# One hybrid layer on one Trainium2 core: how the recurrence gets its copies and diagonal matrices of B, and which engine drives which state

## The chip, the cores and the metric

The kernel runs on one core of a Trainium2 chip, in fp32 throughout. The metric is the device time of one execution in microseconds (us): the median of three runs, 1244.84 us before the change (1244.52 to 1244.94). The engines of the core are TensorE (PE; its weight loads are listed as PEld), VectorE (DVE), ScalarE (ACT), GpSimd (POOL) and SyncE (SP), which here only issues transfers (DMAs). Each runs its own list of instructions in order; they meet through semaphores.

## The reference, cut to what matters

The input x has 32 sequences of 256 tokens with 128 channels. Four layers follow each other, each with a layer norm ahead and a residual add behind: linear attention, a gated feed-forward layer ("ffn1"), a state-space recurrence ("mamba"), and the same feed-forward layer again ("ffn2"). The change lies in the recurrence alone, which computes, for each sequence, 256 inner channels d and 16 states n:

```python
xc = silu(causal_conv4(x @ W_in[:, :256]) + conv_b);  z = x @ W_in[:, 256:]
B_ssm  = (xc @ W_xproj)[..., 16:]              # [b, t, 16], used as B and as C
delta  = softplus(xc @ W_dt + b_dt)
deltaA = exp(delta[..., None] * A);  dx = delta * xc
s_t = deltaA_t * s_{t-1} + dx_t[:, :, None] * B_t[:, None, :]     # the recurrence
y_t = einsum('bdn,bn->bd', s_t, B_t) + Dp * x_t
out = (y * silu(z)) @ W_out
```

## The kernel before

**Units.** A unit is two sequences, 512 tokens, laid along the free dimension with 128 channels on the partitions; there are 16 units. The recurrence of a unit has 16 steps, k = 0 to 15 (`NI`): the half h = k // 8 of the 256 inner channels, times a pair j = k % 8 of the 16 states. In each step a pair of states (128 x 1024 elements) is *driven* (the product dx * B for two states), *scanned* (two DVE scans of 512 elements along time, with the decay factors that ACT writes into three PSUM buffers), and then taken to the output y.

**Two ways to y.** For 12 steps (`READS`, k = 2 to 7 and 10 to 15) POOL multiplies the scanned pair by B (a *read*), and PE adds it to `ps_y` by eight matmuls with the identity (`total`). For the other four steps, two groups of four states (`LIFTED` = (0, 8), so k = 0, 1 and k = 8, 9, the *turned passes*), PE transposes the scanned states (`lift`), ACT copies them out of PSUM (`copy_lift`), and PE multiplies them by diagonal matrices of B (`multiply`, 128 x 32 blocks of `b_diag`). So that a block of 128 columns holds four states by 32 tokens, the four states of such a group lie interleaved, with the state as the fastest index (`quad` and `pair`).

**Who drives.** POOL drives k = 0, 1, 4, 5, 8, 9 and 12 (`POOL_DRIVES`), from `dx` in SBUF; DVE drives the other nine, from a copy of dx that ACT puts into PSUM (`ps_dx`). Both orders are written out by hand: `POOL_PLAN` says at which step of its loop POOL issues which drive (at 14 the two of the next unit), and DVE drives two steps ahead of its scan. POOL also does `take_dx` (dx = delta * xc, 128 x 1024), the four small operations of the layer norm (`gpsimd_rstd`: variance + epsilon, minus the mean, the power -0.5, the shift) and `mask_b`.

**Buffers and B.** `states` has eight slots of one pair, used by k % 8, and `await_slot` makes a drive wait until the pair eight steps back is out of its slot. When ACT has copied B of the next unit from PSUM into `b_t` (16 x 512, `take_b`, at step 4), SP's `spread_b` stores it to DRAM (L876, 32 KB), waits for that, and loads it back: broadcast over the 128 partitions into `b_all` (L882, four chunks of four states, 1 MB each, two full buffers), and into `b_diag` (L886, four transfers for the one group, every fourth partition each). `mask_b` (L909) then zeroes on POOL what is off the diagonal.

**Elsewhere.** On PE the steps of the next units' projections and convolution (`transpose`, `z_matrix`, `conv`, `b_matrix`, `dt_matrix`, `sum_delta`) are placed by hand among `total`, `lift` and `multiply`; ACT has its own such order. DVE computes the norm's statistics of unit u + 2 after step 3 and multiplies y by the gate (`take_y`) at steps 4 and 12.

Of the kernel before, what the change touches and what calls it, by code (L numbers as in the profile page):

```python
# [11 lines left out]
P = 128  # L12
# [3 lines left out]
UC = SU * SEQ  # L16
# [4 lines left out]
DI = 2  # L21
# [76 lines left out]
class Front:  # L98
# [37 lines left out]
    def gpsimd_rstd(self, pool, u):  # L136
# [13 lines left out]
                                ALU.mult).then_inc(self.shift_ready, 1)  # L150

# [602 lines left out]
def mamba_layer(nc, layer, x_res, consts, weights, b_dram):  # L754
# [6 lines left out]
    ND, NSC = 3, 8  # L761
# [13 lines left out]
    POOL_DRIVES = (0, 1, 4, 5, 8, 9, 12)  # L775
    POOL_PLAN = {0: (4,), 1: (5,), 6: (8, 9), 8: (12,), 14: (NI, NI + 1)}
# [10 lines left out]
    with ExitStack() as ctx:  # L787
# [15 lines left out]
        same_t = m.sb("same_t", [P, TB])  # L803
# [4 lines left out]
        b_all = m.sb("b_all", [P, 2, NS, UC])  # L808
# [5 lines left out]
        states = m.sb("states", [P, NSC, GS, UC])  # L814
# [11 lines left out]
        lifted, lift_copied, multiplied, diag_loaded, diag_ready = (  # L826
            m.sem(n) for n in ("lifted", "lift_copied", "multiplied", "diag_loaded", "diag_ready"))

        b_t_ready, b_saved = m.sem("b_t_ready"), m.sem("b_saved")
# [12 lines left out]
        def await_slot(eng, u, k):  # L842

            v, j = (u, k - NSC) if k >= NSC else (u - 1, k + NI - NSC)
            if v < 0:
                return
            assert (j in QUAD_OF) == (k in QUAD_OF)
            if j in QUAD_OF:
                eng.wait_ge(lifted, lifts_to(v, j))
            else:  # L850
                eng.wait_ge(summed, reads_to(v, j))

        def quad(k):

            k0 = k % NSC // 2 * 2
            return states[:, k0:k0 + 2].rearrange("p a g c -> p (a g c)")

        def pair(k):

            if k not in QUAD_OF:  # L860
                return states[:, k % NSC]
            return quad(k).rearrange("p (t a g) -> p a g t", a=2, g=GS)[:, k % 2]

        def blocks(ap):

            return ap.rearrange("p (b t) -> p b t", t=TB)

        @block.sync
        def _(sp):
            def spread_b(u):  # L870
# [4 lines left out]
                after(sp, diag_loaded, 16 * QN * NG * u)  # L875
                sp.dma_start(b_dram[u % 2], b_t[:]).then_inc(b_saved, 16)  # L876
                sp.wait_ge(b_saved, 16 * (u + 1))
                if u >= 2:
                    sp.wait_ge(read_out, reads_to(u - 2, NI - 1))
                    sp.wait_ge(multiplied, NQ * TU * (u - 1))  # L880
# [565 lines left out]
```

## Time and profile before

| | |
|---|---|
| median of 3 runs | 1244.84 us (1244.52 to 1244.94) |
| the profiled execution | 1245.28 us, its span 1243.5 us |
| DVE busy | 1124.5 us (90%) |
| POOL busy | 1100.7 us (89%) |
| PE busy / weight loads | 1031.8 us (83%) / 723.9 us |
| ACT busy | 872.2 us (70%) |
| recurrence layer | from 332.8 us (POOL's first memset) to about 1170 us |

A busy share is the time in which an engine has an instruction under way. "Idle before, releaser" names what the engine had waited for when the idle time ended. In a timeline, instructions of one kind that follow each other are merged (x2, x6), so the time from one start to the next is what one of them takes of its engine, a little less than its listed duration, because they overlap at their ends.

### The profile page before, as it was taken

The numbers are of one execution on the slowest core, as the hardware profiler recorded it, in microseconds if no ns is written. First come the engines' busy times: TensorE is split into PE (matmuls) and PEld (weight loads), VectorE is DVE, ScalarE is ACT, GpSimd is POOL, SyncE is SP. The second block draws the span as 40 slices with busy tenths as digits, with TensorE's granted clock in tenths as the row PEclk, the third lists the DMA queues.
The fourth block names the chain that finished last, engine by engine and source line by source line (L and its number), as shares of the span: only waits on it lengthen the run. The fifth ranks groups of instructions, "written<-read, shape, count | busy, mean of one in ns | idle before, by whom it ended". The sixth has DMA issues, their size and how long they took to land. (4 is left out here: it accounts for less than half of the span.)

```text
span 1243.5 us, 19916 instructions
## 1 busy us (share of the span) xinstructions
PE 1031.8 (83%) x6336; PEld 723.9 (58%) x6336; DVE 1124.5 (90%) x1644; ACT 872.2 (70%) x1573; POOL 1100.7 (89%) x803
## 2 busy tenths in 40 slices
PE   5999899959787888888888888788888887876698
PEld 3666666747544554655655646556566465554466
DVE  4999999979719999999999999999999999999688
ACT  3444444439559788788887887888878878875495
POOL 5888888759538999999999999999999999999696
PEclk9999999969879899999899999998999999987999
DMA  5000000000033032031230330312303203020002
GB/s 189 1 1 0 0 0 0 1 1 2 1 145 145 1 145 113 33 146 41 105 145 1 146 116 30 145 36 111 145 1 146 114 32 145 27 120 1 1 35 102
DMA packets 17911, 82.99 MB, mean 67 GB/s; under 512 B 3872, under 2 KB 4640, under 8 KB 9504
## 3 DMA queue, kind: packets, MB, share of 16 engines
q1 hardware_dynamic: 17824, 81.90, 16.8%
q8 instruction: 46, 0.75, 0.3%
q14 instruction: 41, 0.34, 0.1%
HBM read 77.17 MB, written 4.72 MB: 66 GB/s over the span
## 5 line engine op out<-in xcount | busy, mean ns | idle before, releaser
L976 DVE TENSOR_TENSOR_SCAN mamba_states<-mamba_decay,mamba_states 128x512 f32<-128x512 f32 x512 | 587.2, 1204 | 24.9 <-ACT mamba_decay L1283 22.1
L924 POOL TENSOR_TENSOR mamba_states<-mamba_states,mamba_b_all 128x1024 f32<-128x1024 f32 x192 | 451.7, 2372 | 13.0 <-DVE mamba_states L976 13.0
L1283 ACT ACTIVATE mamba_decay<-mamba_delta,mamba_a_neg 128x510 f32<-128x510 f32 x512 | 345.4, 687 | 94.3 <-DVE mamba_states L976 94.0
L918 POOL TENSOR_TENSOR mamba_states<-mamba_dx,mamba_b_all 128x1024 f32<-128x1024 f32 x112 | 264.5, 2383 | 0.1
L1009 PE MATMUL mamba_ps_y<-ident,mamba_states 128*128 128x128 f32 x1536 | 220.7, 292 | 20.8 <-POOL mamba_states L924 20.7
L1009 PEld LDWEIGHTS mamba_ps_y<-ident,mamba_states 128*128 128x128 f32 x1536 | 185.0, 150 | 82.2 <-issue 46.3
L964 DVE TENSOR_TENSOR mamba_states<-mamba_ps_dx,mamba_b_all 128x1024 f32<-128x1024 f32 x144 | 173.2, 1203 | 27.7 <-ACT mamba_ps_dx L1264 27.7
L625 PE MATMUL att_ps_sum<-att_kv,att_triangle 128*128 128x288 f32 x512 | 142.2, 410 | 18.0 <-POOL att_kv L495 17.2
L495 POOL TENSOR_TENSOR att_kv<-att_qk,att_v_one 128x1152 f32<-128x1152 f32 x64 | 137.7, 2172 | 9.0 <-DVE att_qk L538 7.6
L625 PEld LDWEIGHTS att_ps_sum<-att_kv,att_triangle 128*128 128x128 f32 x512 | 91.4, 191 | 49.6 <-POOL att_kv L495 21.6
L1275 ACT COPY mamba_lifted_st<-mamba_ps_st 128x512 f32<-128x512 f32 x128 | 74.7, 584 | 53.6 <-PE mamba_ps_st L1083 53.6
L1083 PE MATMUL mamba_ps_st<-ident,mamba_states 128*128 128x128 f32 x512 | 79.6, 279 | 32.1 <-ACT mamba_lifted_st L1275 32.1
L556 DVE TENSOR_REDUCE att_num_den<-att_prod 128x144 f32<-128x1152 f32 x64 | 91.0, 1422 | 12.2 <-ACT att_prod L719 11.1
L547 DVE TENSOR_TENSOR att_prod<-att_ps_sum,att_qk 128x576 f32<-128x576 f32 x128 | 94.4, 738 | 5.4 <-PE att_ps_sum L625 5.3
L1083 PEld LDWEIGHTS mamba_ps_st<-ident,mamba_states 128*128 128x128 f32 x512 | 58.7, 142 | 61.3 <-issue 58.8
L377 ACT ACTIVATE ffn_xn<-x_res,ffn_shift,ffn_rstd 128x128 f32<-128x128 f32 x128 | 52.6, 484 | 17.6 <-POOL ffn_shift L247 17.6
L1006 PE MATMUL mamba_ps_t<-mamba_xt,conv_w 128*128 128x512 f32 x128 | 60.0, 611 | 5.8 <-ACT mamba_z_gate L1215 5.8
L1106 PE MATMUL mamba_bank_b<-ident,mamba_y_gated 128*128 128x128 f32 x128 | 22.8, 308 | 49.0 <-ACT mamba_delta L1255 48.2
L158 ACT ACTIVATE att_xn<-x_res,att_shift,att_rstd 128x128 f32 (+1 forms) x64 | 26.4, 482 | 50.0 <-POOL att_shift L149 50.0
L1006 PE MATMUL mamba_bank_b<-mamba_xt,conv_w 128*128 128x512 f32 x128 | 59.9, 592 | 0.0
L902 POOL TENSOR_TENSOR mamba_dx<-mamba_delta,mamba_xc 128x1024 f32<-128x1024 f32 x16 | 38.1, 2378 | 23.4 <-ACT mamba_delta L1255 23.4
L1009 PE MATMUL mamba_ps_y<-mamba_lifted_st,mamba_b_diag 128*32 128x128 f32 x1024 | 55.0, 287 | 2.1 <-ACT mamba_lifted_st L1275 1.8
(141 smaller groups left out, 1846.0 us busy)
## 6 DMA issues: line engine op xcount, KB each, us to landing
mamba_b_all<-b_rows SPq DMA_DIRECT2D x64, 1024.0 KB, 8.4
mamba_b_diag<-b_rows SPq DMA_DIRECT2D x64, 64.0 KB, 9.9
out_x<-x_res SPq DMA_DIRECT2D x16, 256.0 KB, 2.0
x_res<-in_x SPq DMA_DIRECT2D x1, 3584.0 KB, 13.4
x_res<-in_x SPq DMA_DIRECT2D x1, 512.0 KB, 4.0
conv_w<-in_conv_w SPq DMA_DIRECT2D x1, 512.0 KB, 4.3
b_rows<-mamba_b_t SPq DMA_DIRECT2D x16, 32.0 KB, 1.6
w_in<-in_W_in SPq DMA_DIRECT2D x1, 256.0 KB, 9.3
```

The costliest lines, as they stand in the source:

```text
L495: nc.gpsimd.tensor_tensor(kv[:, s, t], k.broadcast_to([P, H, HE, HD]), v.broadcast_to([P, H, HE, HD]), ALU.mult).then_inc(kv_ready, 1)
L547: nc.vector.tensor_tensor(out, sums, q.unsqueeze(3).broadcast_to([P, NBK, HB, HE, HD]), ALU.mult).then_inc(prod_ready, 1)
L556: nc.vector.tensor_reduce(num_den[:, t], prod[:, t, :, :, 0:HD + t], AX_X, ALU.add).then_inc(reduced, 1)
L625: op = nc.tensor.matmul(ps_sum[:, n % 2, b, 0:BC], triangle[:], kv[:, s, t, h:h + HB].rearrange("p h e d -> p (h e d)"), start=True, stop= ...
L918: nc.gpsimd.tensor_tensor(pair(k), dx[:, u % 2, h, :].unsqueeze(1).broadcast_to([P, GS, UC]), b_all[:, u % 2, GS * j:GS * (j + 1), :], ALU ...
L924: nc.gpsimd.tensor_tensor(states[:, k % NSC], states[:, k % NSC], b_all[:, u % 2, GS * j:GS * (j + 1), :], ALU.mult).then_inc(read_out, 1)
L964: nc.vector.tensor_tensor(pair(k), ps_dx[:].unsqueeze(1).broadcast_to([P, GS, UC]), b_all[:, u % 2, GS * j:GS * (j + 1), :], ALU.mult).the ...
L976: nc.vector.tensor_tensor_scan(flat, decay[:, n % ND].rearrange("p s t -> p (s t)"), flat, 0.0, ALU.mult, ALU.add).then_inc(scanned, 1)
L1006: return nc.tensor.matmul(out, lhsT, rhs, start=start, stop=stop)
L1009: return nc.tensor.matmul(out, lhsT, rhs, start=start, stop=stop, is_transpose=turned, skip_group_check=True)
L1083: op = nc.tensor.transpose(ps_st[:, b * P:(b + 1) * P], quad(k)[:, c0:c0 + P], consts["ident"][:])
L1283: nc.scalar.activation(decay[:, n % ND, :, 1:SEQ], seqs(delta[:, u % 2, h, :])[:, :, 1:SEQ], ACT.Exp, scale=a_neg[:, h, GS * j + g:GS * j ...
```

## The change

In the recurrence layer, and in it alone:

- `mask_b` and `same_t` go. SP now writes B of the group element by element onto the diagonals of a region of DRAM that was zeroed at the start (`diag_dram`), and loads the finished matrices into `b_diag` (256 KB, contiguous).
- Chunk 0 of B comes from a second small region, `quad_dram`, in which SP has stored the first four rows of B interleaved, the state fastest. POOL drives all four states of a turned pass in one operation of 2048 elements, instead of two of 1024.
- POOL drives k = 13 as well; DVE has eight drives left.
- The variance + epsilon and the shift are computed by DVE (`vector_var` after step 4, `vector_shift` after step 7); POOL keeps the power.
- `states` is split into six slots for pairs and two for groups of four; `b_all` is a ring of five chunks (40 KB per partition where there were 64), and each chunk waits for the reads of the chunk whose slot it takes.
- On PE, `sum_delta(u + 1, 1)` moves from step 9 to 8, `transpose(u + 2)` from 11 to 10, `z_matrix(u + 2, 0)` from 13 to 14.

```diff
-    POOL_DRIVES = (0, 1, 4, 5, 8, 9, 12)
-    POOL_PLAN = {0: (4,), 1: (5,), 6: (8, 9), 8: (12,), 14: (NI, NI + 1)}
+    POOL_DRIVES = (0, 1, 4, 5, 8, 9, 12, 13)
+    POOL_PLAN = {0: (4,), 1: (5,), 6: (8,), 8: (12,), 9: (13,), 13: (NI,)}
...
+            def load_chunk(u, c):
+                g = u * CHUNKS + c - NBC
+                if g >= 0:
+                    v, d = divmod(g, CHUNKS)
+                    k = NJ + (d + 1) * CN // GS - 1
+                    sp.wait_ge(scanned, (v * NI + k + 1) * GS)
+                    sp.wait_ge(read_out, reads_to(v, k))
+                slot = b_all[:, (u * CHUNKS + c) % NBC]
+                if c == 0:
+                    sp.dma_start(slot.rearrange("p r c -> p (r c)"),
+                                 quad_dram[u % 2].partition_broadcast(P)).then_inc(b_chunk[c], 16)
+                else:
+                    sp.dma_start(slot, b_dram[u % 2, c * CN:(c + 1) * CN, :].partition_broadcast(P)).then_inc(
+                        b_chunk[c], 16)
...
+                sp.dma_start(quad_dram[u % 2].rearrange("(t r) -> r t", r=QN), b_t[0:QN, :],
+                             allow_slow_non_contiguous=True).then_inc(quad_saved, 16)
                 sp.dma_start(b_dram[u % 2], b_t[:]).then_inc(b_saved, 16)
+                sp.wait_ge(quad_saved, 16 * (u + 1))
+                load_chunk(u, 0)
                 sp.wait_ge(b_saved, 16 * (u + 1))
...
                 for i, g in enumerate(GROUPS):
...
+                    diagonal = diag_dram[u % 2, i].rearrange("(l x) -> l x", l=TB)[:, 0:QN * UC]
+                    sp.dma_start(diagonal.rearrange("l (r b t) -> l r b t", r=QN, t=TB)[:, :, :, 0],
+                                 b_dram[u % 2, QN * g:QN * (g + 1), :].rearrange("r (b l) -> l r b", l=TB),
+                                 allow_slow_non_contiguous=True).then_inc(diag_stored, 16)
+                if u == 0:
+                    for c in range(1, CHUNKS):
+                        load_chunk(u, c)
+                sp.wait_ge(diag_stored, 16 * NG * (u + 1))
+                after(sp, multiplied, NQ * TU * (u - 1))
+                for i in range(NG):
+                    sp.dma_start(b_diag[:, u % 2, i, :],
+                                 diag_dram[u % 2, i, 0:P * UC].rearrange("(p c) -> p c", p=P)).then_inc(diag_loaded, 16)
+                if u > 0:
+                    for c in range(1, CHUNKS):
+                        load_chunk(u, c)
...
-                nc.gpsimd.tensor_tensor(pair(k), dx[:, u % 2, h, :].unsqueeze(1).broadcast_to([P, GS, UC]),
-                                        b_all[:, u % 2, GS * j:GS * (j + 1), :], ALU.mult).then_inc(pool_driven, 1)
+                if k in QUAD_OF:
+                    rows = b_all[:, u * CHUNKS % NBC].rearrange("p r c -> p (r c)")
+                    nc.gpsimd.tensor_tensor(quad(u, k).rearrange("p (t r) -> p t r", r=QN),
+                                            dx[:, u % 2, h, :].unsqueeze(2).broadcast_to([P, UC, QN]),
+                                            rows.rearrange("p (t r) -> p t r", r=QN),
+                                            ALU.mult).then_inc(pool_driven, 2)
+                else:
+                    nc.gpsimd.tensor_tensor(pair(u, k), dx[:, u % 2, h, :].unsqueeze(1).broadcast_to([P, GS, UC]),
+                                            b_rows(u, j), ALU.mult).then_inc(pool_driven, 1)
...
+                    if k == 4 and u + 2 < NU:
+                        front.vector_var(dve, u + 2)
+                    if k == 7 and u + 2 < NU:
+                        front.vector_shift(dve, u + 2)
```

## Rows read from the trace of the kernel before

**Rows 1.** Page: busy us (share of the span) of each engine
```profile
PE 1031.8 (83%) x6336; PEld 723.9 (58%) x6336; DVE 1124.5 (90%) x1644; ACT 872.2 (70%) x1573; POOL 1100.7 (89%) x803
```

**Rows 2.** Windows: us, busy (x instructions) of PE, PEld, DVE, ACT, POOL; clock, DMA, GB/s
```profile
455.50:1102.80 647.30, 548.78 (x3695) 371.97 (x3695) 627.63 (x668) 529.97 (x880) 640.17 (x323) 0.96 0.23 91
738.00:740.00 2.00, 2.00 (x15) 1.50 (x12) 1.07 (x1) 1.97 (x4) 2.00 (x2) 1.00 0.98 393
```

**Rows 3.** Timeline of POOL, start and length in us, from unit 2 on
```profile
455.48 2.39 POOL L902 TENSOR_TENSOR mamba_dx<-mamba_delta,mamba_xc 128x1024 f32<-128x1024 f32 x1
...
734.76 0.19 POOL L141 TENSOR_TENSOR mamba_var_eps<-mamba_mean_var,eps 128x4 f32<-128x4 f32 x1
...
735.25 1.01 POOL L146 TENSOR_TENSOR mamba_rstd<-mamba_var_eps,neg_half 128x4 f32<-128x4 f32 x1
736.33 0.20 POOL L149 TENSOR_TENSOR mamba_shift<-mamba_neg_mean,mamba_rstd 128x4 f32<-128x4 f32 x1
736.48 4.68 POOL L924 TENSOR_TENSOR mamba_states<-mamba_states,mamba_b_all 128x1024 f32<-128x1024 f32 x2
741.13 4.73 POOL L918 TENSOR_TENSOR mamba_states<-mamba_dx,mamba_b_all 128x1024 f32<-128x1024 f32 x2
745.81 4.70 POOL L924 TENSOR_TENSOR mamba_states<-mamba_states,mamba_b_all 128x1024 f32<-128x1024 f32 x2
...
778.70 1.26 POOL L909 TENSOR_TENSOR mamba_b_diag<-mamba_b_diag,mamba_same_t 128x512 f32<-128x512 f32 x1
779.93 4.66 POOL L924 TENSOR_TENSOR mamba_states<-mamba_states,mamba_b_all 128x1024 f32<-128x1024 f32 x2
```

**Rows 4.** POOL's line of dx: min/median/max ns, first and last start
```profile
L902 POOL TENSOR_TENSOR mamba_dx<-mamba_delta,mamba_xc x16: 2342/2378/2405, 363.1 to 1102.8; 128x1024 f32<-128x1024 f32 x16
```

**Rows 5.** Timeline of DVE in the same unit
```profile
740.33 2.34 DVE L976 TENSOR_TENSOR_SCAN mamba_states<-mamba_decay,mamba_states 128x512 f32<-128x512 f32 x2 [1.26 <-ACT mamba_decay L1283]
742.59 1.20 DVE L964 TENSOR_TENSOR mamba_states<-mamba_ps_dx,mamba_b_all 128x1024 f32<-128x1024 f32 x1
743.70 2.33 DVE L976 TENSOR_TENSOR_SCAN mamba_states<-mamba_decay,mamba_states 128x512 f32<-128x512 f32 x2
...
766.67 1.20 DVE L964 TENSOR_TENSOR mamba_states<-mamba_ps_dx,mamba_b_all 128x1024 f32<-128x1024 f32 x1
...
778.84 0.28 DVE L133 BATCH_NORM_AGGREGATE mamba_mean_var<-mamba_stats 128x2 f32<-128x6 f32 x3
```

**Rows 6.** POOL's groups by shape: busy us, mean ns of one, idle before
```profile
L495 POOL TENSOR_TENSOR att_kv<-att_qk,att_v_one 128x1152 f32<-128x1152 f32 x64 | 137.7, 2172 | 9.0 <-DVE att_qk L538 7.6 <-issue 0.6
L510 POOL TENSOR_TENSOR att_att<-att_num_den,att_inv_den 128x256 f32<-128x256 f32 x32 | 20.2, 630 | 40.0 <-DVE att_inv_den L562 40.0
L502 POOL TENSOR_TENSOR att_state<-att_total_q,att_same_head 128x144 f32<-128x144 f32 x32 | 15.7, 490 | 1.8 <-ACT att_total_q L714 1.6
```

**Rows 7.** Transfers from 0 to 40 us, the loads at the start
```profile
DMA packets 2722, 5.90 MB, mean 147 GB/s; under 512 B 1312, under 2 KB 2080, under 8 KB 2592
```

**Rows 8.** Transfers from 15.5 to 16 us: packets, MB, share of 16 engines
```profile
q1 hardware_dynamic: 372, 0.11, 89.4%
```

**Rows 9.** Transfers from 735 to 736 us, the store of B
```profile
q1 hardware_dynamic: 32, 0.03, 14.1%
```

**Rows 10.** Timeline of SP's issues, first unit, and one later
```profile
354.67 0.35 SPq L876 DMA_DIRECT2D b_rows<-mamba_b_t  x1
356.27 1.95 SPq L882 DMA_DIRECT2D mamba_b_all<-b_rows  x4
...
784.17 0.32 SPq L876 DMA_DIRECT2D b_rows<-mamba_b_t  x1
```

**Rows 11.** Timeline of DVE at the start of the recurrence
```profile
366.08 1.23 DVE L964 TENSOR_TENSOR mamba_states<-mamba_ps_dx,mamba_b_all 128x1024 f32<-128x1024 f32 x1 [27.72 <-ACT mamba_ps_dx L1264]
367.91 2.34 DVE L976 TENSOR_TENSOR_SCAN mamba_states<-mamba_decay,mamba_states 128x512 f32<-128x512 f32 x2 [0.61 <-POOL mamba_states L918]
```

More of the change, by code:

```diff
@@ L842, in await_slot, with quad, pair, b_rows @@
         def await_slot(eng, u, k):
[L844 to L849, printed above, removed]
-            else:
[L851 to L858, printed above, removed]
-            if k not in QUAD_OF:
[L861 to L866, printed above, removed]
+            if k in QUAD_OF:
+                after(eng, lifted, (u * NQ + QUAD_OF[k] - 1) * TU)
+            else:
+                after(eng, summed, u * NPR + READS.index(k) - NPS + 1)
+        def quad(u, k):
+            return quads[:, (u * NQ + QUAD_OF[k]) % 2]
+        def pair(u, k):
+            if k not in QUAD_OF:
+                return states[:, (u * NPR + READS.index(k)) % NPS]
+            return quad(u, k).rearrange("p (t a g) -> p a g t", a=2, g=GS)[:, k % 2]
+        def b_rows(u, j):
+            g = u * CHUNKS + GS * j // CN
+            r = GS * j % CN
+            return b_all[:, g % NBC, r:r + GS, :]
         @block.sync
         def _(sp):
+            def load_chunk(u, c):
[12 more added lines that the diff above has]
+                        b_chunk[c], 16)
             def spread_b(u):
@@ L889, in _ @@
+            sp.wait_ge(zeros_ready, 1)
+            for par in range(2):
+                for i in range(NG):
+                    sp.dma_start(diag_dram[par, i, 0:P * UC].rearrange("(p c) -> p c", p=P),
+                                 b_diag[:, 0, 0, :]).then_inc(zeros_stored, 16)
+            sp.wait_ge(zeros_stored, 32 * NG)
             for u in range(NU):
@@ L948, in _ @@
             front.vector_stats(dve, 0)
+            front.vector_var(dve, 0)
+            front.vector_shift(dve, 0)
             front.vector_stats(dve, 1)
+            front.vector_var(dve, 1)
             weights.await_on(dve)
@@ L957, in _ @@
             op.then_inc(w_tap_ready, 1)
+            front.vector_shift(dve, 1)
             def drive(u, k):
@@ L981, in take_y @@
                 dve.wait_ge(summed, reads_to(u, h * NJ + NJ - 1))
-                dve.wait_ge(multiplied, TU * (NQ * u + NQ // DI * (h + 1)))
+                dve.wait_ge(multiplied, TU * (NQ * u + sum(k < NJ * (h + 1) for k in LIFTED)))
                 dve.wait_ge(gate_ready, u + 1)
@@ L1159, in _ @@
                         sum_delta(u + 1, 0)
-                    if k == 9 and nxt:
+                    if k == 8 and nxt:
                         sum_delta(u + 1, 1)
@@ L1236, in take_b @@
                 after(act, b_saved, 16 * u)
+                after(act, quad_saved, 16 * u)
                 nc.scalar.copy(b_t[:], bank_a[0:NS, :]).then_inc(b_t_ready, 1)
```

87 lines of the change are left out of this document (43 added, 44 removed).

## The prediction

> **What bounds the kernel now.** I read the page's busy shares first: DVE 90%, POOL 89%, PE 83% [rows 1]. A mean over four layers tells little, so the second view is the table of windows for the steady part of the recurrence: in 647.3 us DVE is busy 627.6 (97%) and POOL 640.2 (99%), ACT 82%, PE 85% [rows 2]. Two engines are full at once, so a gain needs both to get shorter. The timelines then give what one unit costs each. From `take_dx` at 455.48 [rows 3] to the last at 1102.8 [rows 4] are 13 units: **49.79 us per unit**.
>
> POOL, by the distance from one start to the next [rows 3]: a read 2.33, a drive 2.34, the mask 1.23 (778.70 to 779.93), the four norm operations 1.72 (734.76 to 736.48), of which the power is 1.08; `take_dx` is as long as a read. So 12 x 2.33 + 7 x 2.34 + 2.33 + 1.23 + 1.72 = 49.62. DVE has nine drives of 1.11 and sixteen pairs of scans of 2.26; the rest is `take_y`, statistics, and one idle stretch of 1.26 per unit before step 7, ended by ACT [rows 5]. What ends last in a step is thus DVE's own list from step 7 to step 3 of the next unit, ACT's from step 4 to 7, and POOL has 0.17 to spare.
>
> **The change, part by part.**
>
> *DVE.* It loses the drive of k = 13: -1.11 per unit, in the part where it is never idle. It gains two operations of four columns. The nearest rows are aggregations: 0.28 for three with the overlap, so about 0.09 each; with a wait on a result of POOL I take 0.15, bounds 0.05 and 0.3. `vector_var` (after step 4) lies in the part where DVE idles 1.26 for ACT, and costs nothing as long as that idle time stands; without it 0.15 more. `vector_shift` (after step 7) lies on the path: +0.15. Its wait is for POOL's power, issued about 6 us earlier; behind it stand the drive and scans of step 8. **DVE: 49.79 - 1.11 + 0.15 = 48.83.**
>
> *POOL.* It loses the mask (-1.23) and three norm operations (-0.64), gains a drive (+2.34), and two drives of 2048 elements (call one Q) take the place of four of 1024. Without them it has 27.96 + 4 x 2.34 + 2.33 + 1.08 = 40.73. Q is in no row. Its dx is repeated four times along the fastest index; a drive of now repeats it along a slower one. The rows of POOL fall into two classes [rows 6]. Two operations that repeat one input along the fastest index, 256 elements in 630 ns and 1152 in 2172, lie on 189 ns + 1.72 ns per element. Those that read two different full inputs, 144 in 490 and a read's 1024 in about 2350, lie on 186 + 2.11. Neither class changes with a busy DVE: the first `take_dx` ran with DVE idle and is in the spread of 2342 to 2405. So Q is 3.71 or 4.51, less 0.04 of overlap; above that, two plain drives, 4.68. I take 3.67, since the repeated input is what the first two rows share, though they repeat eight times and not four. **POOL: 40.73 + 7.34 = 48.07.** With 4.47 it is 49.67 and nothing is gained.
>
> The Trainium skill (GPSIMD Engine Reference, Performance versus the Vector engine) speaks against this: a two-input operation is held by one shared read port at about 2.6 cycles per element, and it gives 4497 ns for 2048 elements. The rows of 1024 agree with it, those at 1.72 ns per element don't. By the page Q is 4.50 and the layer keeps its length.
>
> *Does POOL still come in time?* With DVE at 48.83 per unit (time 0: DVE's drive for step 2, 766.67 in the trace), scan 5 ends at 19.9, so POOL has Q for k = 8, 9 from 22.2 to 25.9; scan 8 wants it at 26.8. R7, D12, D13, R10, dx, R11, R12 end at 44.5, Q of the next unit at 48.2, wanted at 49.9. The reads of 13 to 15 end 6.3 us into the next unit, about 1 earlier than now. So DVE sets the unit, with about 1 us of cover. The slots are as deep as now for pairs (six reads back is eight steps back) and deeper for the groups. The moves on PE (sum of delta, transposes, `z_matrix`) I cost at nothing: they lie beside DVE's list, and the 1.26 before step 7 comes from the softplus stretch of ACT, which they leave alone.
>
> Gain in steady state: 49.79 - 48.83 = 0.96 per unit, 16 units: **-15.4 us**.
>
> *The transfers.* Each unit gets two stores of 4-byte pieces, 2048 each. That a packet is one contiguous piece shows in the loads at the start: five of 128 rows with 4 or 8 bytes, 128 and 256 short rows more, and 16 completions for each of 18 transfers give the 1312 packets under 512 B [rows 7]. The interleaved store has four rows as its outer index; I take it that its pieces stay on four of 16 engines, 512 each; the other bound is 128 on all 16. The diagonal store has 32 rows: 128 each. What does a 4-byte piece cost (d)? In 0.5 us with mostly tiny packets the engines spent 16 x 0.5 x 0.894 = 7.15 us on 372 packets, 19 ns each, bytes included; taking 0.11 MB off at 25 GB/s an engine (393 GB/s at 98% share [rows 2]) leaves 7 ns [rows 8]. Those are loads. The one store, B to DRAM, spent 2.26 us on 16 packets of 2 KB and 16 completions: 141 ns per data packet at most, 30 ns per packet with the bytes off [rows 9]. So d lies between 7 and 141 ns; I take 19, from the row with many small packets in flight.
>
> The Trainium skill (DMA: Bandwidth & Descriptors, Rules for kernel authors) says the same in words: a strided last dimension becomes one descriptor per element, and a slowest dimension of four confines a transfer to four engines; it advises against both. By it the case with 512 pieces per engine holds, which is the one in my sum.
>
> *At the start* nothing hides these. B is ready at 354.67, and a small store lands in 1.60 (next issue at 356.27) [rows 10]. A chunk is 1.05 MB at 393 GB/s, 2.7. New: 354.67 + 1.6 + 512 x 0.019 = 366.0 for the issue of chunk 0, landing 1.6 + 2.7 later at 370.3; behind it in the same engines the diagonal store (128 x 0.019 = 2.4) and chunk 1 (2.7), so chunk 1 lands at 375.4. DVE's first drive needs chunk 1 and began at 366.08 [rows 11]: 9.3 late. Then POOL's drive is long done, and the 0.61 before the first scan goes, and a little more of unit 0's waits: **+8.5 us**. With d = 7 it is +1, with 30 about +16. Zeroing the regions (four stores at 333) and the memset lie ahead of 354.67 and cost nothing.
>
> *In steady state* the chain starts at 784.17, 17.5 after time 0. SP issues chunk 1 only after the diagonals have been stored: 1.6 + 9.7 + 2.7 + 2.4 + 1.6 + 0.6 = 18.6 later, at 36.1; the read it also waits for (step 7) is done by 30.6. It lands at 40.4, DVE's next drive for step 2 is at 48.8: 8.4 of cover. Chunk 0 lands at 33, wanted at 44.5. Chunks 2 and 3 follow the reads of steps 11 and 13 (42, 50.5), land 4.3 later, and are wanted at 55 and 62. Nothing is added.
>
> **Sum.** Profiled execution 1245.28 (span 1243.5 and 1.78 around it) - 15.4 + 8.5 = 1238.4; it stands 0.44 over the median, so **1238 us** for the median.
>
> **Rivals.**
>
> 1. *The chain of small stores becomes the bound (slower).* Place: SP's wait for the diagonals ahead of chunk 1, which DVE's drive for step 2 waits for. Cover 8.4, cost 640 pieces in a row (512 + 128): it decides from d = 19 + 8400/640 = 32 ns on. At 36 ns each unit waits 2.6, 15 units 38; the start is 20 late; 1245 - 15 + 38 + 20 = about 1288, and steeply more beyond. For it: the store row's 30 ns, and that these are writes to DRAM. Against: that row has one packet per engine and so counts latency, which many in flight share.
> 2. *POOL reads at its slow rate.* Q = 4.47, POOL 49.67: the unit stays at 49.8, the start still costs 7 to 8: about 1252. For it: all of POOL's full-length rows in this layer are of that class. Against: the two rows with a repeated input.
> 3. *The start is nearly free.* The interleaved store spreads over 16 engines, or d is near 7: chunk 1 at about 368 and the whole gain stands: 1244.84 - 15.4 + 2 = about 1231.
> 4. *The change does not do what it says:* DVE's saved drive returns as a wait for ACT, which is full from step 4 to 7. The removed drive is at step 11, where ACT runs ahead; small, counted within the first case.
>
> **How the numbers follow.** This kernel can tell 0.2% (2.5 us) from no change. The forecast case (fast Q, stores hidden in steady state, a late start) gets 0.55; its own range, d from 7 to 30, is 1231 to 1245, of which 0.07 is "same". Rival 3 gets 0.12, faster. Rival 2 gets 0.16: 0.11 slower and 0.05 same, if the start is cheap. Rival 1 gets 0.17, slower. So faster 0.60, same 0.12, slower 0.28. The range 1228 to 1258 leaves out rival 1 and little else.
>
> **What would show it.** Right: dx to dx 48.8 apart; POOL's group of 2048 elements near 3.7 us; DVE's drives 128, not 144; no idle of DVE ended by a chunk of B after unit 0; the first DVE drive near 375; the interleaved store landing 11 us after its issue. Wrong: Q near 4.5; a wait of DVE or POOL on b_all in every unit; the idle time before step 7 grown by what DVE saves; a chunk 0 that lands after 380 in unit 0, which would bring rival 1.

## The result, and the profile after

The changed kernel takes **1257.9 us** (median of 4 runs, 1256.44 to 1263.88) against 1244.89 (1244.52 to 1245.1) for the kernel before: ratio 1.0103, 95% interval 1.0074 to 1.0133. It is 1% slower. The forecast was 1238, faster; the direction was wrong. That 1257.9 still lies at the edge of the range that was given (1228 to 1258) is luck: the range was meant to hold a shorter kernel, and two of the terms it was added up from failed. The profiled execution took 1257.18 us, 11.9 more than the profiled one of before.

The page of the changed kernel, the lines that answer to [rows 1] and to the change (groups: count, busy us, mean ns, idle before and its releaser; transfers: count, KB, us to landing):

```profile
PE 1024.8 (82%) x6336; PEld 710.0 (57%) x6336; DVE 1116.1 (89%) x1659; ACT 873.4 (70%) x1573; POOL 1082.9 (86%) x724
...
L973 POOL TENSOR_TENSOR mamba_states<-mamba_states,mamba_b_all 128x1024 f32<-128x1024 f32 x192 | 452.3, 2381 | 26.3 <-DVE mamba_states L1025 24.9
...
L1013 DVE TENSOR_TENSOR mamba_states<-mamba_ps_dx,mamba_b_all 128x1024 f32<-128x1024 f32 x128 | 154.4, 1206 | 45.8 <-DMA mamba_b_all<-b_rows 44.2
...
L962 POOL TENSOR_TENSOR mamba_quads<-mamba_dx,mamba_b_all 128x2048 f32<-128x2048 f32 x32 | 123.9, 3872 | 12.6 <-DMA mamba_b_all<-b_quads 12.6
```

DVE lost 16 drives and 8.4 us of busy time, POOL 17.8 us. Both engines work less than in [rows 1] and the kernel is longer: the loss is waiting. The group of DVE's drives shows the first place: 44.2 us of idle time ended by a transfer of B.

Timeline of DVE in the changed kernel, the start of the recurrence (against [rows 11]) and the middle (against [rows 5]):

```profile
385.76 1.23 DVE L1013 TENSOR_TENSOR mamba_states<-mamba_ps_dx,mamba_b_all 128x1024 f32<-128x1024 f32 x1 [44.20 <-DMA mamba_b_all<-b_rows]
...
708.40 0.62 DVE L169 SCALAR_TENSOR_TENSOR mamba_shift<-mamba_mean_var,mamba_rstd 128x4 f32<-128x4 f32 x1
...
748.65 0.15 DVE L156 TENSOR_SCALAR mamba_var_eps<-mamba_mean_var 128x4 f32<-128x4 f32 x1
...
755.58 2.34 DVE L1025 TENSOR_TENSOR_SCAN mamba_states<-mamba_decay,mamba_states 128x512 f32<-128x512 f32 x2 [1.18 <-ACT mamba_decay L1337]
757.84 0.62 DVE L169 SCALAR_TENSOR_TENSOR mamba_shift<-mamba_mean_var,mamba_rstd 128x4 f32<-128x4 f32 x1
758.38 1.21 DVE L1013 TENSOR_TENSOR mamba_states<-mamba_ps_dx,mamba_b_all 128x1024 f32<-128x1024 f32 x1
...
765.12 4.76 DVE L1025 TENSOR_TENSOR_SCAN mamba_states<-mamba_decay,mamba_states 128x512 f32<-128x512 f32 x4
...
782.23 1.22 DVE L1013 TENSOR_TENSOR mamba_states<-mamba_ps_dx,mamba_b_all 128x1024 f32<-128x1024 f32 x1 [0.57 <-issue]
```

What to see: the first drive is 19.7 us later than at 366.08. An undisturbed unit lasts 757.84 - 708.40 = **49.44 us** from shift to shift, as from statistics to statistics, where it was 49.80. The shift of four columns takes 0.54 us of DVE (757.84 to 758.38), while `var_eps`, as small, takes 0.06 (its length is 0.15). The four scans of steps 10 and 11 last 0.2 longer than the 4.56 that four scans take elsewhere. The idle time before step 7 is 1.18 where it was 1.26. So 49.80 - 1.11 (the drive) + 0.54 + 0.06 - 0.08 + 0.2 = 49.41. The last row is put down to a wait for chunk 1 of the next unit, which this drive is the first to read, in two of the units only (0.57 here, 0.92 at 1079.92). The row names no releaser; that it is chunk 1 is shown by the run e8_chunks below.

Timeline of SP's issues in the changed kernel, first unit and a later one (against [rows 10]):

```profile
356.98 0.77 SPq L910 DMA_DIRECT2D b_quads<-mamba_b_t  x1
357.80 12.27 SPq L912 DMA_DIRECT2D b_rows<-mamba_b_t  x1
373.93 0.34 SPq L897 DMA_DIRECT2D mamba_b_all<-b_quads  x1
374.31 0.61 SPq L918 DMA_DIRECT2D b_diagonals<-b_rows  x1
...
749.63 0.65 SPq L910 DMA_DIRECT2D b_quads<-mamba_b_t  x1
750.33 13.22 SPq L912 DMA_DIRECT2D b_rows<-mamba_b_t  x1
767.68 0.32 SPq L897 DMA_DIRECT2D mamba_b_all<-b_quads  x1
768.05 0.58 SPq L918 DMA_DIRECT2D b_diagonals<-b_rows  x1
775.55 0.32 SPq L927 DMA_DIRECT2D mamba_b_diag<-b_diagonals  x1
775.96 7.63 SPq L900 DMA_DIRECT2D mamba_b_all<-b_rows  x3
```

From the interleaved store's issue to that of chunk 0 pass 16.95 us at the start and 18.05 in the later unit shown (15.9 to 18.3 over all units), and the plain store of B that is issued behind it holds SP for 12 to 13 us. The account of the 12.0 us by which the layer's last `take_y` is late (1167.30 before, 1179.29 after): the start +19.7 (1.3 of it from ahead of the layer, which is no more than the layer's start differs between executions of these kernels), unit 0 gets 2.1 of it back, the units from its end to the last statistics 3.9, the rest 1.7.

### The profile page after: what moved, and what is told of

Read it like the earlier page. It is cut to its first block and busy times, and to the rows that moved or that the text cites. A ratio compares the mean times of both kernels' runs of the same rounds, so it can differ in the third digit from the quotient of the medians.

```text
span 1255.4 us, 19880 instructions
## 1 busy us (share of the span) xinstructions
PE 1024.8 (82%) x6336; PEld 710.0 (57%) x6336; DVE 1116.1 (89%) x1659; ACT 873.4 (70%) x1573; POOL 1082.9 (86%) x724
## 3 DMA queue, kind: packets, MB, share of 16 engines
q1 hardware_dynamic: 83200, 82.69, 24.7%
## 5 line engine op out<-in xcount | busy, mean ns | idle before, releaser
L973 POOL TENSOR_TENSOR mamba_states<-mamba_states,mamba_b_all 128x1024 f32<-128x1024 f32 x192 | 452.3, 2381 | 26.3 <-DVE mamba_states L1025 24.9
L1025 DVE TENSOR_TENSOR_SCAN mamba_states<-mamba_decay,mamba_states 128x512 f32<-128x512 f32 x384 | 440.1, 1202 | 23.9 <-ACT mamba_decay L1337 20.9
L1062 PE MATMUL mamba_ps_y<-ident,mamba_states 128*128 128x128 f32 x1536 | 207.0, 283 | 12.1 <-POOL mamba_states L973 12.1
L1062 PEld LDWEIGHTS mamba_ps_y<-ident,mamba_states 128*128 128x128 f32 x1536 | 176.2, 145 | 56.7 <-issue 39.3
L1013 DVE TENSOR_TENSOR mamba_states<-mamba_ps_dx,mamba_b_all 128x1024 f32<-128x1024 f32 x128 | 154.4, 1206 | 45.8 <-DMA mamba_b_all<-b_rows 44.2
L967 POOL TENSOR_TENSOR mamba_states<-mamba_dx,mamba_b_all 128x1024 f32<-128x1024 f32 x64 | 150.7, 2386 | 4.6 <-DMA mamba_b_all<-b_rows 4.6
L1025 DVE TENSOR_TENSOR_SCAN mamba_quads<-mamba_decay,mamba_quads 128x512 f32<-128x512 f32 x128 | 149.0, 1205 | 0.7 <-POOL mamba_quads L962 0.7
L962 POOL TENSOR_TENSOR mamba_quads<-mamba_dx,mamba_b_all 128x2048 f32<-128x2048 f32 x32 | 123.9, 3872 | 12.6 <-DMA mamba_b_all<-b_quads 12.6
L1136 PE MATMUL mamba_ps_st<-ident,mamba_quads 128*128 128x128 f32 x512 | 81.6, 283 | 60.0 <-ACT mamba_lifted_st L1329 47.4
L1136 PEld LDWEIGHTS mamba_ps_st<-ident,mamba_quads 128*128 128x128 f32 x512 | 58.9, 144 | 95.0 <-issue 67.8
L178 ACT ACTIVATE att_xn<-x_res,att_shift,att_rstd 128x128 f32 (+1 forms) x64 | 26.3, 482 | 50.1 <-POOL att_shift L149 50.1
L953 POOL TENSOR_TENSOR mamba_dx<-mamba_delta,mamba_xc 128x1024 f32<-128x1024 f32 x16 | 38.0, 2378 | 23.5 <-ACT mamba_delta L1309 23.5
```

Source lines behind the costliest of these rows:

```text
L962: nc.gpsimd.tensor_tensor(quad(u, k).rearrange("p (t r) -> p t r", r=QN), dx[:, u % 2, h, :].unsqueeze(2).broadcast_to([P, UC, QN]), rows. ...
L967: nc.gpsimd.tensor_tensor(pair(u, k), dx[:, u % 2, h, :].unsqueeze(1).broadcast_to([P, GS, UC]), b_rows(u, j), ALU.mult).then_inc(pool_dri ...
L973: nc.gpsimd.tensor_tensor(pair(u, k), pair(u, k), b_rows(u, j), ALU.mult).then_inc(read_out, 1)
L1013: nc.vector.tensor_tensor(pair(u, k), ps_dx[:].unsqueeze(1).broadcast_to([P, GS, UC]), b_rows(u, j), ALU.mult).then_inc(dve_driven, 1)
L1025: nc.vector.tensor_tensor_scan(flat, decay[:, n % ND].rearrange("p s t -> p (s t)"), flat, 0.0, ALU.mult, ALU.add).then_inc(scanned, 1)
L1062: return nc.tensor.matmul(out, lhsT, rhs, start=start, stop=stop, is_transpose=turned, skip_group_check=True)
```

## The experiments

Theories after the result. **A**: the start costs 17 to 20 us and is paid in full. **B**: DVE's shift is slow for a reason of its own and eats half of the gain per unit. **C**: SP's chain has no cover left, so a faster unit runs into the wait for chunk 1. Rivals stand in the expectations.

### Where the price of the interleaved store comes from

```
-  store quad_dram "(t r) -> r t" <- b_t[0:4]          # e1_sixteen
+  after b_saved: copy quad_dram "(t r) -> t r" <- b_dram[0:4] "r t -> t r"
```

> The interleaved copy of the first four rows of B is made from DRAM to DRAM with the 512 tokens as its outer index (2048 pieces of 4 bytes as before, written in the order of their addresses), after the plain store of B, and nothing else is changed. Theory A, the late start is the 512 pieces in a row on each of four engines, at 30 ns each: with 128 pieces on each of sixteen the copy takes about 4 us in place of 15, so chunk 0 of unit 0 is issued near 364 us in place of 373.9, DVE's first drive starts near 376 in place of 385.8, the waits for chunk 1 in two later units (0.57 and 0.92 us) go, and the median is near 1246. Rival B, the price is set by the number of 4-byte writes into the same lines of DRAM, whatever the engines: the copy still takes 15 us, one store later than before, and the median is near 1259. Either way a steady unit stays at 49.44 us.

Measured: 1256.45 (1254.42 to 1258.61), ratio 1.0085 [1.0070, 1.0100]; theory A's 1246 did not come. SP's timeline in this kernel:

```profile
601.43 0.32 SPq L910 DMA_DIRECT2D b_rows<-mamba_b_t  x1
603.00 0.53 SPq L912 DMA_DIRECT2D b_quads<-b_rows  x1
616.47 0.32 SPq L897 DMA_DIRECT2D mamba_b_all<-b_quads  x1
```

The store of B is back at 1.6 us and holds up nothing, but from issue to landing the interleaving takes 13.5 us (12.3 to 14.0 over the units) with the token as outermost index too. So the four rows as outer index are not enough to explain the delay. They are not shown to be harmless either. The busy share of the 16 DMA engines, in tenths and in 40 slices, of this kernel from 603 to 616.45 and of the changed kernel from 750.5 to 767.7:

```profile
DMA  0000697920000002102000000000000000000000
```
```profile
DMA  0111113675235517259243432411211411000000
```

In the changed kernel the pieces are under way until 765.4, shortly before chunk 0 goes out at 767.68. Here they are over by 610.1, seven us after the issue, and the landing comes only at 616.4. What fills these last six us is open; the run also reads B from DRAM instead of from SBUF, so it changes two things at once.

The second test of this is a kernel without interleaved copy (e3, below) that issues one waited store at the end of each unit's list, of three kinds in turn; nobody reads them.

```
+  u % 3 == 0: quad_dram "(t r) -> r t" <- b_t[0:4]    # 2048 pieces side by side    e10_writes
+  u % 3 == 1: far_dram, one piece per 256 bytes       # 2048 pieces
+  u % 3 == 2: as the first, rows 0 and 1 alone        # 1024 pieces
```

> The version without the interleaved copy (quads read the plain rows; it gave 1263), plus one waited store at the end of each unit's list on SP, whose data nobody reads: by unit in turn (a) the interleaved store of four rows, 2048 pieces of 4 bytes 4 to 16 bytes apart, (b) the same pieces 256 bytes apart each, (c) two rows only, 1024 pieces. Theory A (the cost is by piece, wherever it goes): (a) and (b) take the same 13 to 17 us, (c) about half of it plus 1.6. Theory B (pieces that share a line of DRAM hinder each other): (b) takes well under (a), 8 us or less. Either: steady units as in the run without the copy, 50.5, if nothing waits for SP's chain.

Measured: one run, 1278.06. Packets in four stretches of this trace: 529 to 546 (first kind), 586 to 591 and 428 to 434 (second), 478 to 487 (third). In each, nearly all pieces of one store lie:

```profile
DMA packets 2084, 0.14 MB, mean 8 GB/s; under 512 B 2068, under 2 KB 2068, under 8 KB 2068
...
DMA packets 2058, 0.01 MB, mean 2 GB/s; under 512 B 2058, under 2 KB 2058, under 8 KB 2058
...
DMA packets 2092, 0.20 MB, mean 34 GB/s; under 512 B 2068, under 2 KB 2068, under 8 KB 2068
...
DMA packets 1088, 0.38 MB, mean 42 GB/s; under 512 B 1042, under 2 KB 1042, under 8 KB 1042
```

From the first piece to the end of the last, the same 2048 pieces from the same four rows take 14 to 17 us side by side (13 to 16 in the changed kernel) and 5 to 6 us when each lies 256 bytes from the next; half the pieces side by side take 7.2 to 7.7. So for a store of this form the place of the pieces decides, theory B of this expectation: neighbours in DRAM hinder each other. (With an interleaved store waited for at the end, the units behind it are 4 to 6 us longer; the expectation had none.)

### What the interleaved copy buys POOL

```
-  chunk 0 <- quad_dram (state fastest)                # e3_plain
+  chunk 0 <- b_dram rows 0..3; the quad drive reads rows "p r t -> p t r" (2 KB steps)
```

> No interleaved copy at all: chunk 0 is broadcast from the plain rows of B like the other chunks, and POOL's operation on four states reads it with the state as the fastest index, a stride of 2 KB between neighbours, and writes as before. It tells two things apart. Start: without the interleaved store chunk 0 is issued near 359 us and DVE starts near 371 in place of 385.8 (theory: the start is the store). POOL's rate: if only the repeated input made the operation fast, it stays near 3.87 us and the median is near 1242; if the stride costs half as much again, it takes about 5.5 us, POOL's list becomes 52 us per unit, the unit is bound by POOL at about 52, and the median is near 1280.

Measured: 1262.92 (1258.80 to 1264.95), ratio 1.0141 [1.0123, 1.0159]; units of 50.55. The first drive is at 369.15. A quad drive takes 4970 ns instead of 3872. POOL's timeline and DVE's, the latter in two units that follow each other:

```profile
595.36 4.99 POOL L955 TENSOR_TENSOR mamba_quads<-mamba_dx,mamba_b_all 128x2048 f32<-128x2048 f32 x1
```
```profile
598.64 1.73 DVE L169 SCALAR_TENSOR_TENSOR mamba_shift<-mamba_mean_var,mamba_rstd 128x4 f32<-128x4 f32 x1
...
649.19 1.76 DVE L169 SCALAR_TENSOR_TENSOR mamba_shift<-mamba_mean_var,mamba_rstd 128x4 f32<-128x4 f32 x1
```

The start is repaired but for 3.1 us (366.08 before the change), and the steady unit loses 1.1. At first I put that down to POOL's longer list alone. The DVE rows show where it goes: the shift lasts 1.73 instead of 0.62, 1.1 more. From the end of one shift (600.37) to the start of the next pass 48.82 us, as in the changed kernel (708.40 + 0.62 to 757.84: 48.82). So the whole 1.1 lies in the shift, which ends with the longer quad drive (595.36 + 4.99 = 600.35).

### The drive of k = 13

```
-POOL_DRIVES = (0, 1, 4, 5, 8, 9, 12, 13)              # e4_drive13
+POOL_DRIVES = (0, 1, 4, 5, 8, 9, 12)
```

> The drive of step 13 goes back from POOL to DVE; all else is as changed. It prices that edit in the changed kernel. Theory A, DVE sets the unit: 49.44 + 1.11 - 0.2 (the wait for ACT at step 11 goes) = 50.3, 16 units, median near 1271. Rival B, the unit is set by the loads of B or by ACT: it grows by less than 0.4, median under 1264.

Measured: 1269.5 (1268.51 to 1275.15), ratio 1.0189 [1.0175, 1.0203]; units of 50.35, 0.9 more. The drive that went to POOL is worth 12 us of this kernel; POOL has the time for it. The unit is theory A's 50.3, which counts on 0.2 of waiting at step 11 to go. DVE's scans of steps 10 and 11 in this kernel, with the returned drive between them:

```profile
772.43 2.30 DVE L1025 TENSOR_TENSOR_SCAN mamba_states<-mamba_decay,mamba_states 128x512 f32<-128x512 f32 x2
...
775.78 2.32 DVE L1025 TENSOR_TENSOR_SCAN mamba_states<-mamba_decay,mamba_states 128x512 f32<-128x512 f32 x2
```

Together 2.30 + 2.32 less 0.08 of overlap, 4.54, where the changed kernel has 4.76: the 0.2 is gone.

### The shift

```
-  DVE: shift = -mean * rstd                           # e2_pool_shift
+  DVE: neg_mean = -mean (beside var_eps);  POOL: shift = neg_mean * rstd, behind the power
```

> The product that makes the norm's shift goes back to POOL; DVE only negates the mean beside the epsilon (one input, four columns). Theory A, the shift on DVE costs 0.54 us of DVE's list per unit instead of 0.15 because it reads two inputs from SBUF while POOL has an operation under way: the steady unit goes from 49.44 to about 48.95, POOL's own 0.2 us disappears in its idle time, and 14 units give 6 to 7 us: median near 1251. Rival B, the missing gain of the steady unit lies elsewhere (ACT's list, or the waits for B): the unit stays within 0.1 of 49.44 and the median within 2 of 1257.9.

Measured: 1256.79 (1253.20 to 1261.94), ratio 1.0091 [1.0069, 1.0114]. Undisturbed units are **48.89**, as theory A of this expectation has it, but the time hardly falls: six waits for chunk 1 (0.59, 1.60, 0.94, 0.27, 0.93, 1.66) give 6.0 us back. One of them, on DVE:

```profile
681.64 1.22 DVE L1015 TENSOR_TENSOR mamba_states<-mamba_ps_dx,mamba_b_all 128x1024 f32<-128x1024 f32 x1 [1.60 <-issue]
```

That the shift costs half a microsecond is settled by this; why it does was open. My first reason was its two SBUF inputs:

```
-  shift = (mean * -1) * rstd                          # e5_oneinput
+  shift = mean * -1
```

> The changed kernel with DVE's shift reading one SBUF tensor instead of two (the product with the inverse deviation is left out, so the values of the recurrence are not the reference's). Theory (two SBUF inputs on DVE beside a busy GpSimd make the small operation 0.61 us): the shift takes about 0.15 us and the unit falls from 49.44 to about 49.0, as far as the waits for chunk 1 let it. Rival (the operation is long because of its wait or its place behind the scan): it stays at 0.5 to 0.6 us and the unit at 49.4.

Measured: one run, 1255.27; the shift lasts 0.61 and the unit 49.44, just as before. This kernel leaves out the product with the inverse deviation. The theory fell. The timelines of this kernel (DVE, then POOL) and of the changed one (POOL) gave the next:

```profile
756.43 0.62 DVE L169 TENSOR_SCALAR mamba_shift<-mamba_mean_var 128x4 f32<-128x4 f32 x1
...
753.16 3.87 POOL L961 TENSOR_TENSOR mamba_quads<-mamba_dx,mamba_b_all 128x2048 f32<-128x2048 f32 x1
```
```profile
754.57 3.87 POOL L962 TENSOR_TENSOR mamba_quads<-mamba_dx,mamba_b_all 128x2048 f32<-128x2048 f32 x1
758.39 2.39 POOL L973 TENSOR_TENSOR mamba_states<-mamba_states,mamba_b_all 128x1024 f32<-128x1024 f32 x1
```

The shift ends at 757.05 in the one and 758.46 in the other, POOL's quad drive at 757.03 and 758.44. In the unit where the shift shows 0.44, it begins at 808.14 and ends 0.01 behind the quad drive. The length of 0.61 is thus no price of the operation; it is what is left of POOL's instruction when DVE gets there. Two kernels test that by moving the shift:

```
   scan(7): g = 0                                      # e13_mid
+  shift
   scan(7): g = 1
-  shift
```

> The changed kernel with the shift between the two scans of step 7, some 1.1 us earlier than now. Theory (DVE's shift waits until GpSimd's running instruction ends): it still ends with the quad drive of k = 8, lasts 0.61 + 1.12 = 1.7 us, and everything behind it comes 1.1 later: unit 50.5, total about 1257 + 16 = 1273. Rival (fixed cost of 0.54 beside a busy GpSimd): shift 0.61, unit 49.44, total 1256.

Measured: one run, 1266.71; units of 50.55, the shift 1.72, in 13 of 13 steady units within 0.02 us of the end of the quad drive. DVE and POOL:

```profile
760.32 1.72 DVE L169 SCALAR_TENSOR_TENSOR mamba_shift<-mamba_mean_var,mamba_rstd 128x4 f32<-128x4 f32 x1
761.96 1.21 DVE L1025 TENSOR_TENSOR_SCAN mamba_states<-mamba_decay,mamba_states 128x512 f32<-128x512 f32 x1
...
758.17 3.85 POOL L962 TENSOR_TENSOR mamba_quads<-mamba_dx,mamba_b_all 128x2048 f32<-128x2048 f32 x1
```

A fixed cost would have left the unit at 49.44. The total is 6 below the expected 1273: the thirteen steady units grew by 14.4, but in this execution the layer began 2.4 earlier, unit 0 was 1.3 shorter, and the waits for chunk 1 (1.2) were gone.

The probe puts an operation that nobody waits for on DVE, in five forms, behind the scans of steps 1, 10 and 14:

```
+  if k in (1, 10, 14): one of tensor_scalar | scalar_tensor_tensor | tensor_tensor | copy | memset,
+                       128x4, by u % 5                # e11_probe
```

> The version with the plain first chunk, chunks 1 and 2 early and the shift on GpSimd, plus one operation of 128x4 on DVE after the scans of steps 1, 10 and 14, in one of five forms by unit: one SBUF input and a scalar; two SBUF inputs and a scalar; two SBUF inputs; copy; memset. Nobody waits for them. Theory: those forms that need what GpSimd holds end with GpSimd's running instruction, lasting anything from 0.15 to 2.4 us; the memset (and the statistics, which show 0.06 and 0.18 beside a busy GpSimd) does not. Rival: all last 0.15 to 0.6 wherever GpSimd stands. By the theory a unit with three such operations is up to 7 us longer.

Measured: one run, 1326.5. DVE's rows, with POOL's behind them:

```profile
751.25 1.39 DVE L1064 SCALAR_TENSOR_TENSOR mamba_probe_two<-neg_half 128x4 f32<-128x4 f32 x1
...
858.72 1.39 DVE L1068 COPY mamba_probe_copy<-neg_half 128x4 f32<-128x4 f32 x1
...
909.16 0.06 DVE L1070 MEMSET mamba_probe_memset<- 128x4 f32 x1
...
695.05 6.00 DVE L1062 TENSOR_SCALAR mamba_probe_scalar<-neg_half 128x4 f32<-128x4 f32 x1
...
748.75 3.87 POOL L974 TENSOR_TENSOR mamba_quads<-mamba_dx,mamba_b_all 128x2048 f32<-128x2048 f32 x1
...
692.54 3.87 POOL L974 TENSOR_TENSOR mamba_quads<-mamba_dx,mamba_b_all 128x2048 f32<-128x2048 f32 x1
696.36 4.67 POOL L985 TENSOR_TENSOR mamba_states<-mamba_states,mamba_b_all 128x1024 f32<-128x1024 f32 x2
```

Four forms wait: where they come while an instruction of POOL runs, they last 0.3 to 6.0 us and end 0.01 to 0.04 us behind one, but for one that comes 0.05 us ahead of such an end and lasts 0.14 (751.25 + 1.39 = 752.64; 748.75 + 3.87 = 752.62). The memset never waits: nine of nine at 0.06. The row of 6.00 is worse than expected: that operation let not only the quad drive pass, but the two reads behind it as well (696.36 + 4.67 = 701.03). Behind step 14 this happened in eight units, while in four the operation lasted 1.3 to 1.4. When DVE comes in at the first end and when only after several was not settled.

The Trainium skill (SBUF — State Buffer, Who interferes with whom) has this rule: VectorE and GpSimd share one pair of SBUF ports, held for a whole instruction; a VectorE operation with two SBUF inputs contends with a GpSimd instruction that reads SBUF, and a copy or tensor-scalar form can do so too, when its operands meet certain conditions. For the four small forms and the memset the traces agree, 0.3 to 6.0 against 0.06. The scans beside a busy POOL stay at 1.12 from start to start. They are no case against the rule: their decay factors lie in PSUM, so only one of their two inputs comes from SBUF. No run here has a scan with both inputs in SBUF.

### The start and the chain

```
-  unit 0: interleaved store, plain store, chunk 0 from quad_dram, diagonals, chunks 1 to 3   # e7_start
+  unit 0: plain store, chunks 0 to 3 from b_dram, diagonals; quad drives of unit 0 with 2 KB steps
```

> The changed kernel with another unit 0 alone: there the first chunk is the plain copy of the four rows (no interleaved store ahead of it), the quad drives of unit 0 read it with 2 KB strides (4.97 us each instead of 3.87, as in the run without the interleaved copy), and all four chunks are issued before the diagonal's store. Units 1 to 15 are as in the changed kernel. Theory (the start costs 19.7 us, of which about 2.1 come back in unit 0): DVE's first drive moves from 385.76 back to about 369.5, the steady unit stays 49.44, and the time is 1257.4 - 16.3 + about 2 for the lost recovery and the slower quad drives = about 1243 (1240 to 1247), below the kernel before or equal to it. Rival (the late start is only where a wait that is due anyway is seen, so that the steady chain of SP decides the end): the first drive comes early, but the time falls by less than 6, to 1252 or more.

Measured: 1247.43 (1243.23 to 1252.56, 12 runs), ratio 1.0015 [1.0001, 1.0029], 10.5 less than the changed kernel; in the profiled run (1243.23) 14 less. The first drive is at 366.29, waiting for ACT as before the change; steady units 49.45. The profiled run gives what was expected (14.3 less). By the medians 10.5 of the 19.5 us that the first drive gained arrive at the end, just outside the expected 1240 to 1247. So the rival fell and the start is the larger part of the loss, but theory A's "in full" is too strong. Without it the changed kernel is level with the one before.

```
   chunk 0                                             # e8_chunks, units 1 to 15, with e2's shift
+  chunk 1
   store of the diagonals
+  chunk 2
   wait for it, load the diagonals
-  chunks 1 to 3
+  chunk 3
```

> The changed kernel with the shift's product back on GpSimd (as in the earlier run, which gave 1256.8 with undisturbed units of 48.89) and another order on SP in units 1 to 15: chunk 1 is issued before the diagonal's store and chunk 2 before the wait for that store, so only chunk 3 is behind the diagonal. Theory (the cover of SP's chain is gone: chunk 1 lands too late once the unit is 48.9): DVE's waits for chunk 1 (0.3 to 1.7 us in most units) go, all units are 48.9, and the time is 1256.8 minus the sum of these waits, 6 to 8 us: 1249 to 1251. Rival (the waits are due to something else, such as the transfer bandwidth, and only move to chunk 2 or the diagonal): units stay at 49.5 in the mean and the time stays at 1255 to 1258.

Measured: 1247.62 (1245.33 to 1251.90, 12 runs), ratio 1.0009 [0.9996, 1.0022]; 9.2 less than with the old order. SP's timeline in this kernel:

```profile
760.35 0.32 SPq L901 DMA_DIRECT2D mamba_b_all<-b_quads  x1
760.77 0.37 SPq L904 DMA_DIRECT2D mamba_b_all<-b_rows  x1
761.19 0.58 SPq L924 DMA_DIRECT2D b_diagonals<-b_rows  x1
768.60 0.32 SPq L904 DMA_DIRECT2D mamba_b_all<-b_rows  x1
770.98 0.32 SPq L935 DMA_DIRECT2D mamba_b_diag<-b_diagonals  x1
```

Chunk 1 now goes out 0.4 us behind chunk 0 instead of 8.3, and every steady unit is 48.87 to 48.91, with one of 49.2. No wait for chunk 1 is left: theory C holds. The waits were worth 6.0 us and the median fell by 9.2, below the expected 1249 to 1251; the other 3 are not accounted for.

> Both of the other two runs of this call together: plain first chunk in unit 0, shift's product on GpSimd, chunks 1 and 2 ahead of the diagonal. If the start and the steady unit add up, 1257.4 - 14 - 8 = about 1235 (1232 to 1239), with the first DVE drive at about 369.5 and units of 48.9. If they overlap (one hides the other), 1240 or more.

Measured: **1235.08** (1232.82 to 1237.92), ratio 0.9919 [0.9902, 0.9937]. First drive at 366.02, twelve units at 48.88 to 48.90 (the one before them 50.65). The two gains add up; this version is 10 us faster than the kernel before.

```
-  POOL's shift and DVE's neg_mean                     # e12_early, otherwise e9
+  DVE: shift ahead of the scans of step 7, in the idle time before them
```

> Plain first chunk in unit 0, chunks 1 and 2 ahead of the diagonal, and the shift back on DVE as in the changed kernel, but ahead of step 7's scans instead of behind them: there DVE idles 1.2 us for ScalarE, and GpSimd ends a read and starts its quad drive. Theory (the shift on DVE does not start until GpSimd's running instruction has ended: in the changed kernel each shift ends within 0.02 us of the end of the quad drive, 758.46 and 758.44, 411.12 to 412.11 and 412.09, 808.58 and 808.57): placed there it is done in the idle time, and the unit is 48.83 or 0.06 above or below the 48.89 of the version with the shift on GpSimd; total 1234 to 1236. Rival (a fixed 0.54 us for a small operation on DVE beside GpSimd): also hidden in the idle time, same total; it shows a duration of 0.61 where the theory wants one that ends with GpSimd's read. Third: it is issued just behind the start of the quad drive and then lasts 3.8 us: unit 51.5, total 1275.

Measured: 1236.11 (1233.22 to 1238.13), ratio 0.9916 [0.9894, 0.9937], units of 48.90. DVE and POOL:

```profile
782.73 0.32 DVE L169 SCALAR_TENSOR_TENSOR mamba_shift<-mamba_mean_var,mamba_rstd 128x4 f32<-128x4 f32 x1
784.01 2.34 DVE L1032 TENSOR_TENSOR_SCAN mamba_states<-mamba_decay,mamba_states 128x512 f32<-128x512 f32 x2 [0.96 <-ACT mamba_decay L1344]
...
780.67 2.36 POOL L980 TENSOR_TENSOR mamba_states<-mamba_states,mamba_b_all 128x1024 f32<-128x1024 f32 x1
```

The shift waits 0.32 for POOL's read (783.05 against 783.03) in time that DVE idles anyway. One operation moved by two scans is worth the same as the move to POOL.

## Why the prediction was wrong

*DVE's sum.* The saved drive, -1.11, was right, and so were the hidden `var_eps` and the idle time before step 7 (1.18 where it should stay at 1.26). The term that failed is `vector_shift`, taken as 0.15 with bounds of 0.05 and 0.3: it measured 0.54, outside both. The price was taken from the statistics' small operations, which don't wait for POOL; the probe shows that this form does. `var_eps` (748.65) comes in a gap of POOL, whose next read starts when it is over, and so never meets this wait. POOL's row:

```profile
748.82 2.37 POOL L973 TENSOR_TENSOR mamba_states<-mamba_states,mamba_b_all 128x1024 f32<-128x1024 f32 x1 [1.13 <-DVE mamba_states L1025]
```

"With a wait on a result of POOL" named the wrong wait: not the semaphore, but POOL's running instruction. The fourth rival (a new wait for ACT, counted as small) is there with 0.2 per unit, in steps 10 and 11; with the drive back on DVE it goes (e4_drive13), and it also stands in the 1235 version. Together the unit gained 0.36 instead of 0.96: 9.6 us of the 15.4 gone over 16 units.

*POOL's sum.* Q at 3.87 is in the fast class, 0.16 above the 3.71 expected; POOL has time left and the second rival fell. The Trainium skill's 4497 ns for two inputs of 2048 elements (GPSIMD Engine Reference, Performance versus the Vector engine) stands between the two measured here: 3872 with neighbouring elements of B, 4970 with 2 KB steps. How the operand is laid out decides on either side of that figure.

*The start.* +8.5 was forecast, with "+16" for 30 ns a piece. Measured by the sum's own step, (16.95 - 1.6) / 512 = 30 ns. The step that failed is the choice of d = 19 from a row of loads, against the store row's 30. The picture behind it was off as well: pieces per engine do not set the time by themselves, since apart in DRAM the same store from the same four rows takes 5 to 6 us, and with the token outermost the copy still takes 13.5 to land. The Trainium skill's rule of the engine count (DMA: Bandwidth & Descriptors, Rules for kernel authors), by which the sum's case was chosen, is thus not enough to price this transfer. That the plain store waits in SP behind the interleaved one cost almost nothing: chunk 0 waits for the interleaved store anyhow, and the next issue follows 0.4 later. The first drive came at 385.76, 10.4 behind the forecast 375.4: 5.6 are this price (16.95 against 11.3), 2.3 lie ahead of the store (its issue at 356.98 instead of 354.67), and 2.4 between the issue of chunk 0 and the drive (11.8 against 9.4). Of the 2.3, 1.3 is the later start of the layer; the other 1.0 is no more than this stretch differs between the kernels that have the same code there (21.9 to 23.5 from the layer's first statistics to the first store). And 2.1 were made up in unit 0, not the 0.8 forecast.

*The cover in steady state.* 8.4 us were forecast, about none was there. In the unit shown the interleaved store took 18.05 from issue to issue instead of 11.3 (+6.8), and chunk 1 was issued 26.3 behind the first store, not 18.6 (+7.7); over the steady units these are 15.9 to 18.3 and 24.7 to 26.7. The first rival's mechanism is thus at work, at its very threshold: it priced the chain at d = 32 and over, and by the sum's own step 28 to 33 were met. In the changed kernel it costs little (0.6 and 0.9 us in two units) only because the shift keeps the unit long; with the shift gone it took back 6 us.

*The sum by the measured terms*, read off the same two traces and so no test of them: the profiled execution before is 1245.3; the start costs 19.7 - 2.1, the later units and the rest give 3.9 + 1.7 back: 1257.3, measured 1257.2.

## What to carry to other kernels

A small operation that moves to VectorE costs what GpSimd has still to do when it arrives: put it where VectorE idles or GpSimd has a gap, and don't price it from a form that never waits. A layout change that is made by storing single elements side by side is priced by stores of that layout, up to the landing, and its first use has nothing to hide it: give the first unit the plain path. Where one queue carries a slow store, look at everything issued behind it, and put what is wanted first ahead of it.

## What the hardware showed that was not expected

- 128x4 operations on VectorE, alone 0.14 to 0.18 us, last 0.3 to 6.0 us beside GpSimd's running instructions and end within 0.01 to 0.04 us of the end of one. Form and number of SBUF inputs (one or two) don't matter among four forms; a memset (0.06) and the scans (1.12, one input from SBUF and one from PSUM) are not held.
- 2048 pieces of 4 bytes from SBUF into DRAM: 13 to 17 us side by side, 5 to 6 us at 256 bytes' distance. While the first of these is under way, the next issue on the same queue is held for 12 to 13 us (0.3 us otherwise). From DRAM to DRAM with the token outermost the pieces are over in 5 to 7 us, but the copy lands 12 to 14 us after its issue.
- A two-input operation of 2048 elements on GpSimd: 3.87 us with the operand contiguous, 4.97 us with 2 KB steps, the other input repeated four times in both.
